# A delta-rule recurrence on one core: two heads in a loop body, and unread matmuls among the merges of a step

## The edit

The loop body holds two heads (16 steps) and runs three times, and the last two heads follow outside of it. The loads of the tables, once a head, and their waits are counted per head inside the body. Each step gets matmuls of the identity with `Sdec` (128 rows, 256 columns, f32) into a half of a PSUM bank that nothing reads before it is written anew. The few words of the change call them five; the diff places four: two ahead of the first merge (not in the first step of a body), one behind that merge and one behind the second. `Sdec` is cleared once ahead of the recurrence.

```diff
--- before.py
+++ after.py
@@ -660,10 +660,11 @@
                 for bank in SP + PR:
                     dve.memset(bank[:, :], 0.0).then_inc(dve_s, 1)
                 dve.memset(XN[:, :, :, :], 0.0).then_inc(dve_s, 1)
+                dve.memset(Sdec[:, :, :], 0.0).then_inc(dve_s, 1)
                 for e in range(2):
                     rows = slice(64 * e + C, 64 * e + SPAN)
                     dve.tensor_copy(ZM[rows, :, :, C:], bcast(bcast(ident[rows, rows], 1, SUPER), 1, PAIRS)).then_inc(dve_s, 1)
-                dve.wait_ge(dve_s, 8)
+                dve.wait_ge(dve_s, 9)
         fresh()
 
         RUNS, WRITES = SUPER, SUPER - 1
@@ -716,7 +717,7 @@
                         load_tab(h0, range(4))
                         load_g(n0 + 1)
                         load_eg(n0 + 1, (odd + 1) % 2)
-                    ran = prepared = loads = 0
+                    ran = prepared = loads = tables = 0
                     for k, (runs, prepares, more) in enumerate(steps):
                         now, par = parts(k)
                         if prepares:
@@ -737,12 +738,13 @@
                             load_win(n)
                             sp.wait_ge(scored, SUPER * (k + 1))
                             load_g(n)
-                            if k == 6:
+                            if k % B == 6:
 
                                 sp.wait_ge(rot_k, NT * (k + 1))
-                                load_tab(h0 + 1, (0, 1))
+                                load_tab(h0 + k // B + 1, (0, 1))
                                 sp.wait_ge(rot_q, NT * (k + 1))
-                                load_tab(h0 + 1, (2, 3))
+                                load_tab(h0 + k // B + 1, (2, 3))
+                                tables += 1
                             if k:
                                 sp.wait_ge(qd_done, 5 * k)
                             load_eg(n, now)
@@ -760,8 +762,8 @@
                     if prepared:
                         sp.wait_ge(l_v, 32 * prepared)
                         sp.wait_ge(l_col, 16 * prepared)
-                    if first or any(more and k == 6 for k, (_, _, more) in enumerate(steps)):
-                        sp.wait_ge(l_tab, 256)
+                    if first or tables:
+                        sp.wait_ge(l_tab, 256 * max(first, tables))
 
                 @block.scalar
                 def _(act):
@@ -881,8 +883,8 @@
                             t = slice(128 * i, 128 * i + 128)
                             plane = 2 if query else par
                             if i == 0:
-                                if first or k == 7:
-                                    dve.wait_ge(l_tab, 256)
+                                if first or k % B == 7:
+                                    dve.wait_ge(l_tab, 256 * (k // B + 1))
                                 if k + sets:
                                     dve.wait_ge(act_t, 4 * (k + sets))
                                 if k:
@@ -1108,6 +1110,11 @@
                             pe.matmul(KS[:, 1].rearrange("p a v -> p (a v)"), ident[:, :], Sdec[:, :, :].rearrange("p a v -> p (a v)"),
                                       start=True, stop=False)
 
+                        def stay_busy():
+
+                            pe.matmul(KS[:, 0].rearrange("p a v -> p (a v)"), ident[:, :], Sdec[:, :, :].rearrange("p a v -> p (a v)"),
+                                      start=True, stop=True)
+
                         def write_state(c):
 
                             if c == 0 and k:
@@ -1140,8 +1147,13 @@
                             for r in range(4):
                                 transposes(0, r)
                         if runs:
+                            if k:
+                                stay_busy()
+                                stay_busy()
                             merge(0, 0)
+                            stay_busy()
                             merge(0, 1)
+                            stay_busy()
                             merge(1, 0)
                         jobs = [lambda: merge(1, 1)] if runs else []
                         if prepares:
@@ -1186,9 +1198,9 @@
         ACT_PLACES = [1, 1, 1, 1, 1, 1, 0, 0, 1, 1, 1, 2, 1, 1, 2, 0]
 
         emit(-1, 0, 1, [(False, True, True)], first=True)
-        with nc.Fori(0, H - 1) as r:
-            emit(r * B, r, 0, [(True, True, True)] * B)
-        emit(NSEQ - B, H - 1, 0, [(True, True, k < B - 2) for k in range(B - 1)] + [(True, False, False)])
+        with nc.Fori(0, H // 2 - 1) as r:
+            emit(r * 2 * B, r * 2, 0, [(True, True, True)] * 2 * B)
+        emit(NSEQ - 2 * B, H - 2, 0, [(True, True, k < 2 * B - 2) for k in range(2 * B - 1)] + [(True, False, False)])
 
 
 def experts(nc, sems, fresh, x, Wg, Wo, gate_w, w13, w2, c_small, ident, XN_s, O_s, out):
```

## What the kernel has to compute

```python
def step(S, inp):
    q_t, k_t, v_t, b_g, b_beta = inp
    S = S * jnp.exp(b_g)[..., None, None]
    kv = jnp.einsum('mbhk,mbhkv->mbhv', k_t, S)
    dv = (v_t[None] - kv) * b_beta[..., None]
    S = S + k_t[..., :, None] * dv[..., None, :]
    o_t = jnp.einsum('mbhk,mbhkv->mbhv', q_t, S)
    return (S, o_t)
_, ys = jax.lax.scan(step, S0, (qt, kt, vt, gt, bt))
o = jnp.einsum('tmbhv,hm->bthv', ys, mode_w)
```

## Baseline

| what | value |
|---|---|
| time, median of 3 runs (lowest to highest) | 4784.49 us (4767.33 to 4787.22) |
| time of the profiled execution | 4793.02 us |
| its span in the profile | 4790.8 us |
| PE busy | 4015.4 us (84%) |
| DVE busy | 3652.5 us (76%) |
| ACT busy | 2902.2 us (61%) |
| granted TensorE clock, whole span | 0.873 |
| granted clock in nine stretches of 200 us, 500 to 2300 us, all in the recurrence | 0.89, 0.90, 0.85, 0.90, 0.86, 0.90, 0.90, 0.91, 0.89 |

### Its profile

One profiled execution on the slowest core, in us unless ns is written; L12 is line 12 of the kernel. 1 busy time (PEld: TensorE's weight loads), 2 busy tenths in 40 slices (PEclk: granted clock), 3 DMA queues, 4 the chain that ended last, 5 costly groups with the idle time before them and its releaser, 6 DMA issues. The chain is left out here.

```text
span 4790.8 us, 195228 instructions
## 1 busy us (share of the span) xinstructions
PE 4015.4 (84%) x85713; PEld 3307.7 (69%) x85713; DVE 3652.5 (76%) x7742; ACT 2902.2 (61%) x9736; POOL 371.3 (8%) x156
## 2 busy tenths in 40 slices
PE   5502999889988998889889988898899889987999
PEld 2201777777777777777777777777777777775666
DVE  6754888778877887788778877887788778854655
ACT  5742666666666666666666666666566666654443
POOL 1221000000000000000000000000000000000000
PEclk8755889889888998899889988998899889988999
DMA  4675222322232223222322231223122312203110
GB/s 119 167 182 133 52 51 56 83 53 52 52 87 53 52 52 87 53 52 52 87 53 52 52 87 47 57 52 87 40 59 58 82 44 58 57 10 83 36 31 7
DMA packets 283082, 314.77 MB, mean 66 GB/s; under 512 B 135768, under 2 KB 182752, under 8 KB 278112
## 3 DMA queue, kind: packets, MB, share of 16 engines
q1 hardware_dynamic: 282208, 301.99, 26.7%
HBM read 232.70 MB, written 69.21 MB: 63 GB/s over the span
## 5 line engine op out<-in xcount | busy, mean ns | idle before, releaser
L926 DVE TENSOR_TENSOR run_SC<-run_SP,run_DB 128x512 f32<-128x512 f32 x512 | 350.1, 687 | 474.6 <-PE run_SP L1057 468.3
L943 DVE TENSOR_TENSOR run_XL<-run_XL,run_EL 128x30 f32<-128x30 f32 (+14 forms) x1920 | 637.3, 332 | 66.0
L942 DVE TENSOR_TENSOR run_EL<-run_AL,run_XL 128x30 f32<-128x30 f32 (+14 forms) x1920 | 636.7, 332 | 66.0
L1053 PE MATMUL run_SP<-run_KP 64*32 64x128 f32 x8192 | 624.8, 302 | 24.5 <-DVE run_KP L901 12.7
L980 POOL TENSOR_TENSOR run_DB<-run_DB,run_below 128x2048 f32<-128x2048 f32 x64 | 297.9, 4655 | 3613.7 <-DVE run_XL L943 3487.9
L801 ACT ACTIVATE run_DB<-run_DB,run_col 128x64 f32<-128x64 f32 x2048 | 537.3, 337 | 12.0 <-POOL run_DB L980 4.2
L1053 PEld LDWEIGHTS run_SP<-run_KP 64*32 64x32 f32 x8192 | 465.6, 119 | 101.8 <-issue 50.0
L859 ACT COPY run_S<-run_KS 128x256 f32<-128x256 f32 x448 | 166.9, 373 | 556.5 <-PE run_KS L1118 556.5
L808 ACT ACTIVATE run_KD<-run_PR,run_col 128x64 f32<-128x64 f32 x2048 | 471.6, 327 | 12.9 <-PE run_PR L1073 6.8
L846 ACT ACTIVATE run_R<-run_KS,run_col 128x64 f32<-128x64 f32 x1792 | 416.0, 323 | 102.8 <-PE run_KS L1082 102.4
L1057 PE MATMUL run_SP<-run_KP 64*32 64x64 f32 x8192 | 454.5, 243 | 0.0
(11 more groups left out here) (201 smaller groups left out, 7588.8 us busy)
## 6 DMA issues: line engine op xcount, KB each, us to landing
run_DB<-G_s SPq DMA_DIRECT2D x256, 256.0 KB
run_EG<-EG_s SPq DMA_DIRECT2D x128, 512.0 KB, 8.9
run_tab<-TAB_s SPq DMA_DIRECT2D x128, 256.0 KB, 10.5
KQ_s<-proj_win SPq DMA_DIRECT2D x32, 768.0 KB, 7.8
run_win<-KQ_s SPq DMA_DIRECT2D x64, 384.0 KB, 3.1
TAB_s<-tab_tab SPq DMA_DIRECT2D x128, 128.0 KB, 2.4
run_V<-V_s SPq DMA_DIRECT2D x128, 128.0 KB, 2.6
V_s<-proj_vv SPq DMA_DIRECT2D x64, 128.0 KB, 3.1
```

The source lines that it names most:

```text
L942: v.link(dve.tensor_tensor(e, bcast(AL[:, r + 1:, r], 2, done), bcast(XL[:, r, 0:done], 1, rows), ALU.mult))
L943: less = dve.tensor_tensor(XL[:, r + 1:, 0:done], XL[:, r + 1:, 0:done], e, ALU.subtract)
L1053: pe.matmul(out[64 * e:64 * e + C, p].rearrange("p (z u) i -> p z (u i)", z=2), KP[f, par, p, t0:t1], KP[f, kq, p, t0:t0 + SPAN], start=Tr ...
```

## Expected

The prediction took TensorE to set the pace of the recurrence wherever its clock is low. From 4784 us it added 32 for matmuls and took off 134 for the clock and 19 for boundaries: 4663, stated as 4670 us, between 4560 and 4810.

## Timing with the edit

The edit saved 3.0% of the run time.

The changed kernel takes 4635.85 us (median of 4 runs, 4622.18 to 4648.85) against 4780.83 us before (4767.33 to 4787.22): a ratio of 0.970, 95% interval 0.9663 to 0.9737. The mean granted clock of the span rose from 0.873 to 0.917.

What follows compares the result with a forecast made beforehand.

Steps and rivals of the forecast that it cites:

- Half the low time goes, worth 134 us: In the recurrence, the added matmuls take away 6.4 us low a step, at 0.33 us per us, over 64 steps.
- They act because they fill TensorE's waits or its stretches of small matmuls, with work of the full array: Added matmuls put full-array work where TensorE waits or runs 32x32 corners, just before the clock falls; half the low time goes.
- The four matmuls take 1.6 us; charge 0.5 us a step, 32 us: Two matmuls fit the 1.69 us wait before the first merge; two lengthen the merges: 32 us charged in 64 steps.
- Four boundaries at 4.7 us, 19 us: The doubled body removes 4 boundaries between bodies, where TensorE idled 6.38 us against 1.69 us within a body: 19 us saved.
- The sum: Whole kernel: 4784 + 32 - 134 - 19 = 4663 us, with 4670 us given as the prediction.
- TensorE is busy 80 to 100% of the time: Inside the recurrence TensorE is busy that share and sets the pace wherever its clock is low.

## Review

### Why the prediction was right

**The main cause.** The unread matmuls of the full array at the start of each step keep TensorE's clock at 2.4 GHz for longer. With both parts of the change the kernel takes 4635.9 us instead of 4780.8, and spends 420 us of the recurrence (64 steps, one pair of head and sequence each) at 1.2 GHz instead of 854. With the matmuls alone it took 4704.6 us, and 453 us were low in the execution profiled, the fastest of four. With the two-head body alone it took 4743.9 us and 811 us were low. With both parts but the matmuls cut to a 32x32 corner of the array, equally long, it took 4774.7 us and 858 us were low.

**"Half the low time goes, worth 134 us."** Right: 434 of 854 us went. Over 46 steps without a boundary or arriving tables, the step's length follows its low time with 0.34 us a microsecond in both kernels (the prediction read 0.33 from two steps), which makes 148 us. That the price is not 0.5 fits VectorE's 49 us of work a step, which doesn't speed up with TensorE; no run took the two apart.

**"They act because they fill TensorE's waits or its stretches of small matmuls, with work of the full array."** The full array is the part that holds. Filling the wait with small corners took away no low time. Full matmuls took it away at both places: with only the two in the wait, 690 us were low instead of 811, and the two among the merges took away 270 us more. Whether those two act by the share of the array alone, or also because they hold the small matmuls apart, no run shows.

**"The four matmuls take 1.6 us; charge 0.5 us a step, 32 us."** The first number is a misreading: the row of 0.70 us, marked x2, is one matmul that leaves two records. The four take 1.13 us for the two in the wait and 0.70 us for each of the others, 2.5 us. The charge of 0.5 us was fair all the same, without having been derived from it. The two in the wait cost nothing, as the wait was there. From the start of the first merge to that of the third it was 3.38 us in a step before and is 3.75 us in one now; over 18 steps, the same ones in both kernels, the mean went from 3.03 to 3.58 us. The straight lines put the cost at 0.34 us a step. In 64 steps that is 22 to 35 us. The corner kernel's 31 us over the two-head body alone are another thing: there the same stretch was no longer (3.20 against 3.21 us), and about 16 of the 31 us are the 47 us more at the low level.

**"Four boundaries at 4.7 us, 19 us."** This is the term that was mis-sized. The two-head body alone brought 39 us. In the four steps concerned it took 28.9 us off, 7.2 each, and with them went 29 us of low time, which at 0.34 is 10 us; the rest, 4.8 us each, is the idle time that was forecast. Another 13 us came off the 46 steps without a boundary, 7 of them by the same price from 21 us less at the low level; why those steps changed is open. With the matmuls in place the same four steps fell from 273.4 to 226.1 us, 11.8 each, and their low time from 94 to 24 us, again leaving 5.8 us each for the idle time. Part of that fall is due to the matmuls, as the first step of a body has none ahead of its merges and these four were no longer first. So the forecast had the idle time right and left out the low clock that goes with it. The whole exceeds the sum of its parts by 28 us in the medians but by 7 us in the profiled executions, and the runs with the matmuls alone lie 45 us apart, so no gain from the two together is shown.

**The sum.** In the profiled executions the recurrence became 159 us shorter. 148 us for the clock and about 21 for the idle time, less 22 to 35 of cost, make 134 to 147 of them; the rest is open. The medians differ by 145 us. The forecast of 4670 us was 34 us too high: the clock's term was 14 us too small, the numbers of the sum give 4663 and not 4670, the kernel before was taken 4 us too slow, and the rest lies within what is open.

**"TensorE is busy 80 to 100% of the time."** Not in the stretches that the prediction read: at the starts of steps they have 7.27, 7.70 and 7.91 us of 10, and that is where the waits stand that two of the matmuls fill.

**How the clock behaved.** The granted clock of the span was 0.873 before, 0.917 after, and 0.871 with the corner matmuls, although TensorE was busy for 91% of the recurrence there against 89% before. The Trainium skill, "TensorE: Matmul & The Clock Gate", Part 1, "What's actually happening", says that activity of TensorE releases a throttle which is the default, at 1.2 GHz against 2.4. The trace agrees on the two levels, and that added work can raise the clock (0.873 to 0.917). The same section of the Trainium skill says that the gate goes by how busy TensorE has been. Here TensorE was busy more in the corner kernel and the clock was no higher (0.871), so the measurement decides: more busy time alone did not hold the clock. The same page of the Trainium skill, under "Architectural detail", describes the array as sixteen 32x32 sub-arrays. That the gate counts the sub-arrays in use was not shown by any run.

### What to carry to other kernels

Where the granted clock falls in a stretch in which TensorE is busy, look at how much of the array its matmuls fill: small ones with few rows and columns can be what lets it fall, and a few full ones among them may pay although nobody reads them (here some 2.5 us of them a step, for 7.8 us less at the low level in an undisturbed one). Price a change of the clock by the slope of step length against low time in the trace, here 0.34, and not by one half. When a barrier is taken out, count the low clock that goes with it too: with the longer body alone it was worth half as much as the idle time. And in a row of the profile, see how many records one instruction of the program leaves before its time is shared out.

### What the runs showed of the hardware

TensorE lost its clock while it was 100% busy: in the changed kernel it ran merges of 32x32 and two full matmuls from 2194.73 us without a pause, and the clock fell to 0.50 at about 2200.0 us. A matmul of 256 columns on a 32x32 corner takes as long (374 ns a record) as on the full array (379 ns), and four of them a step kept the clock up no better than none (0.871 against 0.875). The length of a step at full clock is steady: ten of the 18 such steps of the changed kernel took 54.06 to 54.11 us, the others up to 56.4, and the same values return with the matmuls alone.
